# Loading every second adjacency block through ScalarE's DMA queue instead of SyncE's

## What was changed

Odd blocks that reuse a slot, except the last two blocks, are issued by ScalarE. Its program takes up the load for the slot of block n at the head of its iteration n, after a wait for the mask of block n and after all work of its earlier iterations. SyncE skips these blocks and issues the others as before. Slots, sizes and semaphores are the same.

```diff
+        def by_act(n):
+            return n % 2 == 1 and before_in_slot[n] is not None and n < WHOLE
...
             for n in range(BLOCKS):
                 c, b = divmod(n, B)
                 slot, before = raw_slot(n), before_in_slot[n]
-                if before is not None:
+                if before is not None and not by_act(n):
                     sp.wait_ge(masks_ready, before + 1)
-                if n < WHOLE:
+                if by_act(n):
+                    pass
+                elif n < WHOLE:
                     sp.dma_start(raw_block(n), adj[c, b].rearrange("p t w -> p (t w)")).then_inc(adj_landed[slot], 16)
...
             high(0)
             high(1)
+            def load_next(n):
+                for later in range(n + 1, min(n + RAW + EARLY + 1, BLOCKS)):
+                    if before_in_slot[later] == n and by_act(later):
+                        c, b = divmod(later, B)
+                        act.wait_ge(masks_ready, n + 1)
+                        act.dma_start(raw_block(later), adj[c, b].rearrange("p t w -> p (t w)")).then_inc(
+                            adj_landed[raw_slot(later)], 16)
+
             for n in range(BLOCKS):
+                load_next(n)
                 if n < C - SOON_Q:
                     store_inputs(SOON_Q + n)
```

## What the kernel has to compute

```python
def _L0(input, adj, W, b, a):
    h = tanh(input @ W + b); inp = input @ W
    e = (h @ a)[:, 0]
    mask = (adj > 0) & (sum(h, axis=1) != 0)[None, :]
    scores = where(mask, e[None, :], -1e30)
    w = where(mask, exp(scores - max(scores, axis=1)), 0)
    return (w / maximum(sum(w, axis=1), 1e-30)) @ inp
def _L1(x, adj, W, a):
    h = x @ W
    e = leaky_relu((h @ a[:D, 0])[:, None] + (h @ a[D:, 0])[None, :])
    return elu(softmax(where(adj > 0, e, -1e12), axis=1) @ h)
x = layernorm(x + _L0(x, adj, W0, b0, a0))      # x: 8192 x 128
x = layernorm(x + _L1(x, adj, W1, a1))
```

## Baseline

| | |
|---|---|
| median of 3 runs | 914.53 us |
| profiled execution | 915.92 us, span of its slowest core 912.8 us |
| spans of the 8 cores | 900.2 to 912.8 us |
| busy: PE, DVE, POOL, ACT | 726.9, 676.7, 244.2, 209.2 us |
| DMA packets | 279.09 MB, mean 306 GB/s |
| SyncE's hardware queue | 277.43 MB, 91.2% of 16 engines' span |
| an adjacency block, issue to landing (median) | 10.8 us |
| one issue on SyncE | 0.33 us |
| VectorE's masks waited for blocks | 108.4 us in 100 waits |
| TensorE's sums (L473) waited for masks | 133.5 us in 98 waits |

### One profiled run, no edit

How to read it: one execution, slowest core, us unless ns; L and a number is a source line. 1 busy time by engine, 2 the same in 40 slices (tenths; PEclk the granted TensorE clock), 3 DMA queues, 4 the chain that set the end, 5 groups by cost and what they waited for, 6 DMA issues and landing times.

```text
span 912.8 us, 24114 instructions; the slowest of 8 cores (900.2 to 912.8 us)
## 1 busy us (share of the span) xinstructions
PE 726.9 (80%) x10690; PEld 679.9 (74%) x10690; DVE 676.7 (74%) x1320; ACT 209.2 (23%) x365; POOL 244.2 (27%) x157
## 2 busy tenths in 40 slices
PE   7968969778788787869878787879878787878661
PEld 2768868778788777869778787869778787878661
DVE  0599668886777778676777777777677777766988
ACT  4669961011011110101011110101011011101123
POOL 0000113231332314122332413123232403223653
PEclk9999999989999999999989999999999799999976
DMA  8999999999999999999999999999999999999200
GB/s 256 338 290 303 344 341 332 322 337 299 336 323 326 342 328 343 325 330 319 331 340 323 336 326 337 328 336 326 334 344 317 335 312 337 328 334 339 106 1 23
DMA packets 44375, 279.09 MB, mean 306 GB/s; under 512 B 5232, under 2 KB 6640, under 8 KB 11760
## 3 DMA queue, kind: packets, MB, share of 16 engines
q1 hardware_dynamic: 43552, 277.43, 91.2%
q10 hardware_dynamic: 720, 0.13, 0.1%
HBM read 277.02 MB, written 0.52 MB: 304 GB/s over the span
## 4 chain that ended last, share of the span: by engine, by line
DMA 37%; DVE 29%; PE 28%; issue 4%; ACT 2%; DVEq 0%; SPq 0%; ACTq 0%
DMA raw<-adj 37%; PE psum L473 16%; DVE masks L875 13%; PE psum L550 6%; DVE late L1010 3%; DVE y L912 2%; DVE stats L887 2%; PE psum L395 2%; PE psum L515 1%; PE psum L508 1%; DVE raw L994 1%; ACT own L660 1%; PE psum L413 1%; DVE mv L890 1%; DVE late L970 1%
## 5 line engine op out<-in xcount | busy, mean ns | idle before, releaser
L473 PE MATMUL psum<-rows,masks 128*128 128x129 f16 x8192 | 535.2, 224 | 145.9 <-DVE masks L875 133.5
L473 PEld LDWEIGHTS psum<-rows,masks 128*128 128x128 bf16 x8192 | 499.3, 100 | 172.3 <-DVE masks L875 163.7
L875 DVE TENSOR_SCALAR masks<-raw,wg 128x2048 bf16<-128x2048 int32 (+1 forms) x250 | 336.4, 1354 | 125.9 <-DMA raw<-adj 108.4
L1138 POOL TENSOR_TENSOR late<-own,late 128x512 bf16<-128x512 fp8e4 x112 | 182.2, 1632 | 513.6 <-DVE late L994 513.6
L550 PE MATMUL psum<-late 128*128 128x129 f16 x1792 | 126.3, 224 | 0.9 <-DVEq L1013 0.9
L550 PEld LDWEIGHTS psum<-late 128*128 128x128 bf16 x1792 | 114.0, 100 | 2.1 <-POOL late L1138 1.3
L994 DVE SCALAR_TENSOR_TENSOR late<-es_bc,neg_ed,own 128x512 bf16<-128x512 f32 x112 | 85.1, 759 | 0.1
L1010 DVE SCALAR_TENSOR_TENSOR late<-late,factors,psum 128x387 f32<-128x387 f32 (+1 forms) x120 | 49.8, 478 | 36.3 <-PE psum L550 36.3
L660 ACT ACTIVATE own<-masks 128x2048 fp8e4<-128x2048 bf16 x32 | 59.8, 1900 | 3.4 <-DVE masks L875 3.4
L1143 POOL TENSOR_TENSOR x_sums<-x_sums,x1T 128x512 f32<-128x512 f32 x16 | 28.5, 1779 | 108.5 <-ACT x1T L687 108.5
L671 ACT ACTIVATE staged<-psum 128x258 f32<-128x258 f32 x32 | 12.0, 385 | 165.9 <-PE psum L473 165.9
(11 more groups left out here) (130 smaller groups left out, 436.6 us busy)
## 6 DMA issues: line engine op xcount, KB each, us to landing
raw<-adj SPq DMA_DIRECT2D x242, 1024.0 KB, 10.8
late<-adj SPq DMA_DIRECT2D x10, 1024.0 KB, 13.7
own<-xT SPq DMA_DIRECT2D x16, 256.0 KB, 8.2
x_in<-x SPq DMA_DIRECT2D x16, 256.0 KB, 10.7
raw<-adj SPq DMA_DIRECT2D x8, 256.0 KB, 6.4
masks<-adj SPq DMA_DIRECT2D x1, 1024.0 KB, 11.9
rows<-adj SPq DMA_DIRECT2D x1, 1024.0 KB, 14.0
out<-masks SPq DMA_DIRECT2D x1, 256.0 KB, 2.3
```

Source lines behind the costliest of these rows:

```text
L473: last = nc.tensor.matmul(psum[:, sum_bank(c, half), pair * DE:pair * DE + DW], mask[:, t * CW + i * P:t * CW + (i + 1) * P], rows[:, b * ...
L875: nc.vector.tensor_scalar(masks[:, n % MASKS, part], raw_block(n)[:, part], 0.0, mask_w[:, b:b + 1], ALU.is_gt, ALU.mult).then_inc(masks_r ...
L1138: nc.gpsimd.tensor_tensor(mask1(c, s, 1), own[:, half, c * CT + t], mask1(c, s, 0), ALU.subtract).then_inc(mask_d_ready, 1)
```

## Timing with the edit

Run time went up by 2.8%.

The changed kernel takes 941.14 us (median of 4 runs, 938.39 to 942.61) against 914.34 us before, a ratio of 1.0277 with a 95% interval of 1.0236 to 1.0318.

What follows compares the result with a forecast made beforehand. It took the adjacency transfer for the bound: 853 us plus 60 us behind the last block make the 913 us span, unchanged; 914.5 us plus 3.5 us of added idle DMA gave 918 us, range 902 to 938.

Steps and rivals of the forecast that it cites:

- the loading for the bound: Between 300 and 800 us, the adjacency transfer sets the pace: 277.43 MB at 331 GB/s take 838 us, no byte removed.
- about 60 us that do not change: Behind the last block, after loading ends: about 60 us the change leaves untouched.
- the case that two queues fill the engines better: During loading, 335 GB/s instead of 331: 838 us become 828, kernel about 904 us; chance of over 0.5% faster 0.24.
- 2 us of lateness alone: At block 4 of a column, ScalarE stores x1T first, 2.1 us late; a block takes 10.8 us, so no engine idles.
- the order term: Two queues land blocks in pairs, less outstanding: 0.2 to 0.3 us more idle DMA per column, 3 to 4 us together.
- the reserve thin once per column: Behind mask 8 VectorE frees no slot for 7 us; in the stretch behind, DMA share falls to 0.97, rate to 317 GB/s.
- the pause behind mask 8 as 7 us: From the end of mask 8 at 469.92 to mask 9 at 476.91, VectorE frees no slot for 7 us.

## Afterwards

### Why the prediction was wrong

**The main cause.** Putting every second adjacency block on a second DMA queue costs the kernel 26.8 us (914.34 to 941.14 us, ratio 1.0277), because neighbouring blocks then arrive closer together and less is outstanding when VectorE pauses; the DMA engines, which set the pace, run out of work. Their busy share between 300 and 800 us fell from 0.99 to 0.96 and their rate from 331 to 319 GB/s. With all blocks back on SyncE's queue but issued at ScalarE's moments, the kernel took 914.20 us, a ratio of 1.0008 (0.9980 to 1.0035), so it is the second queue and not who gives the sign to load. With each block split over both queues by words, so that whole blocks are completed one by one again, two queues were not slower than one (955.33 against 965.77 us for the same split on one queue). That leaves the order of arrival; the step from pairs to the smaller reserve is read from the traces and was not isolated by a run that changes nothing else.

The traces of all 8 cores, from one profiled execution of each kernel, give it in numbers for the columns between 300 and 800 us. VectorE pauses twice in a column, between masks 3 and 4 and between masks 8 and 9. "Behind block 4" is 5 to 15 us after the end of mask 3, "behind block 8" 20 to 30 us after it, and the reserve is what has been issued but whose packets have not begun.

| kernel | DMA idle behind block 4, us | behind block 8, us | per column, us | reserve at the end of mask 3, blocks | lowest reserve behind it |
|---|---|---|---|---|---|
| before | 0.04 | 0.25 | 0.36 | 2.96 | 1.00 |
| one queue, ScalarE's timing | 0.27 | 0.36 | 0.68 | 2.93 | 0.64 |
| changed: two queues | 1.48 | 0.62 | 2.23 | 2.57 | 0.26 |
| two queues, ScalarE's load not late | 0.62 | 1.34 | 2.04 | 2.48 | 0.44 |
| blocks split by words, two queues | 0.46 | 0.49 | 0.90 | 2.62 | 0.72 |
| blocks split by words, one queue | 0.60 | 0.34 | 0.90 | 2.62 | 0.77 |

A column takes 53.3 us in the changed kernel and 51.4 before, and its 1.87 us of added idle DMA are all of that. With whole blocks the reserve at the end of mask 3 is smaller only where there are two queues: 2.57 and 2.48 blocks against 2.96 and 2.93.

The Trainium skill, page "DMA: Bandwidth & Descriptors", section "Queues, rings and completion order", says that a DMA engine takes turns between the queues that have work for it, packet by packet, and the section "Issuing engines are not separate DMA queues" says that transfers started by different engines run on the same 16 DMA engines and interleave. The trace agrees: on the slowest core blocks land by turns 2.3 and 4.0 us apart, where it was 3.1 to 3.3 us each time on one queue, and the rate divided by the busy share is 332 GB/s with two queues and 334 with one.

**What bounds the kernel.** The prediction took the loading for the bound, 277.43 MB at 331 GB/s, followed by about 60 us that do not change. That held: the last 62 us after answer to the last 61 us before, and the new rate between 300 and 800 us, applied to all bytes, gives more than the loss (870 - 838 = 32 us, with 26.8 measured).

**The gain that could have come.** It named 904 us for the case that two queues fill the engines better. Nothing of that came: between 300 and 800 us only 0.01 of the time had been idle before, so there was next to nothing for a second queue to fill.

**Late issues.** ScalarE issues the load for the slot of block 5 only after it has waited for x1T. The prediction said that 2 us of lateness alone leave no engine without work. With one queue that is nearly so: the same lateness cost no time that can be measured (ratio 1.0008), though it took the lowest reserve from 1.00 to 0.64 blocks. With two queues the reserve is smaller already, and the traced column shows the late issue (475.98 us for a mask that ended at 474.48) inside a gap of 2.8 us. Issued in time, the kernel with two queues took 933.56 us, ratio 1.0210 (1.0158 to 1.0262): about a quarter of the loss is gone by the middle values, but the intervals allow none of it and also more than half. The idle time behind block 4 shrank, and that behind block 8 grew.

**The step that failed** is the order term, the idle time that the uneven arrival adds: "0.2 to 0.3 us more of idle DMA for each of 15 columns, 3 to 4 us together". (15 columns make 3.0 to 4.5 us.) The direction and the mechanism were named, but 26.8 / 15 = 1.8 us per column were lost. The prediction called the reserve thin once per column, behind mask 8, and priced only that pause. There its size was about right: 0.25 to 0.62 us of idle time. The larger part came earlier, behind mask 3: 0.04 to 1.48 us. It also read the pause behind mask 8 as 7 us, to the start of mask 9; a slot comes free at the end of a mask, at 478.20, so it was 8.3 us. From the end of mask 3 to the end of mask 5 it is 9.15 us (453.60 to 462.75), in which only the slot of block 4 is freed.

The sum for that stretch can be made. A block takes about 3.1 us (1.05 MB at 337 GB/s). Before, 2.96 blocks in reserve and the one issued behind mask 4 last for about 12.3 us, 3 us longer than those 9.15 us; the next load had these 3 us to begin in, and the share stayed at 1.00. After, 2.57 and one last for about 11.1 us. The load behind mask 5 was issued 1.5 us late, 10.65 us into the stretch, which leaves it less than half a microsecond to begin in. In the traced column the engines were not busy again before about 479: they ran dry. The prediction had said that less would be outstanding, but did not subtract it, nor the lateness, from the stretch in which the fewest slots come free.

### What to carry to other kernels

When loading bounds a kernel and a ring of few buffers is used in order, keep the blocks on one queue: here a second queue brought no rate, as the DMA engines were already 0.99 busy, and it delivered blocks unevenly, which took about 0.4 blocks from a reserve of 3. Before such a change, add up for each stretch how many blocks are outstanding at its start, how many slots are freed in it and how long it lasts; a reserve that just suffices gave no sign in the profile before (share 1.00). Do it for every pause, not only for the one that shows. And test a second queue and the new issuer's timing apart, since a semaphore in place of the transfer separates them in one run.

### What was not expected of the hardware

- Half blocks of 64 partitions x 8 KB run far slower than whole ones, with the engines always busy: 243 GB/s on one queue and a kernel 34% slower, against 331 GB/s for 128 partitions x 8 KB. On two queues it was 27% slower.
- Halves of 128 partitions x 4 KB cost 5.4% on one queue (314 GB/s at a share of 0.98) and 4.1% on two (321 GB/s at 0.97). For these smaller transfers a second queue does help, by 10 us. Why is open; on one queue SyncE's issuing is 2% of the chain of work that ended last, with two it does not show there.
- In the changed kernel GpSimd's subtraction of 128 x 512 (line L1154) takes 1.84 us in the mean, before 1.63 us, and VectorE's mask step (line L1010) 0.89 us instead of 0.76. With one queue and ScalarE's timing they are 1.67 and 0.78 us. The timeline shows long ones where masks come one right after the other: L1010 at 452.60 takes 1.59 us while GpSimd's subtraction of 451.57 takes 2.08, against 0.74 us at 445.91 and 1.10 us at 446.73. The kernel's loading is what sets its pace, so no time is put down to this.
